# Projection, attention and expert block on one core: weight loads in quarters, context keys before the last q chunk, and the first up products inside the output projection

### Which function is being tuned?

```python
# B, L, DM = 8, 112, 512; T = 375 context rows; 16 q heads, 4 kv heads of 128
# 8 experts, top 2, inner size 352, and one shared expert of 704
def block(x, ctx, g_xattn, g_ffn, ...):
    x = x + tanh(g_xattn) * attn(layernorm(x), ctx)
    return x + tanh(g_ffn) * ffn(layernorm(x))

def attn(x, ctx):
    q, k, v = x @ wq, x @ wk, x @ wv
    k_ctx, v_ctx = ctx @ wk_ctx, ctx @ wv_ctx
    q, k, k_ctx = rms(q, qn), rms(k, kn), rms(k_ctx, kn)   # per head
    q, k = rope(q), rope(k)                                # not k_ctx
    K, V = cat([k_ctx, k]), cat([v_ctx, v])                # 375 + 112 keys
    scores = q @ K.T / sqrt(128) + mask                    # causal on the 112
    return (softmax(scores) @ V) @ wo

def ffn(X):
    s = sigmoid(X @ gate_w.T)
    idx = top2(s + router_bias); w = s[idx] / sum(s[idx])
    routed = sum_e w_e * ((silu(X @ W1[e]) * (X @ W3[e])) @ W2[e])
    return routed + (silu(X @ sw1.T) * (X @ sw3.T)) @ sw2.T
```

### What was edited?

1. `wqkv` chunks and the first context are loaded as four quarters each, spread over the row stores of a chunk. The split of the third chunk's weights is moved to the end of the k chunk.
2. The q rows' square sums are taken by ScalarE (four activations with an accumulator each) in place of one activation and a VectorE reduction.
3. The context is split one chunk earlier; the three context key products of batch 0 go ahead of the last q chunk, and their norms are worked during it. Two value tiles follow that chunk, the third goes into the attention's second step. In the last chunk VectorE takes the rope's addition from GpSimd for four tiles.
4. The first q rows, the mask and three quarters of the q factors are loaded before the projections' block ends.
5. In the output projection a tile's products are cut in half and the transposition of the tile before stands between the halves; both `keep_busy` at its end go, and the first half of shared tile 0 (24 matmuls by `first_up`, two lots of 12) stands there.
6. In the last stage the split of tile 0 is gone, TensorE starts with the second half of tile 0, the last fold of the logits follows it, the first silu is put ahead of the sigmoid, and the first expert's weight load also waits for `h_done` 2.

```diff
@@ self_projections @@
-                        if t == (2 if m == 0 else 1):
+                        if m not in (2, NCH - 1) and t == (2 if m == 0 else 1):
                             weight(m + 1, 1 - par, k + par)
-                        if m == NCH - 1 and t == 3:
+                        if m == NCH - 2 and t == 3 or m == NCH - 1 and t == 1:
                             weight(m + 2, par, k + 1)
+                        if m == NCH - 1 and t < NCT:
+                            act.wait_ge(tiles["kproj"], t + 1)
...
-                            nc.scalar.activation(sq[buf][:], src, ACT.Square).then_inc(squared, 1)
+                            for h in range(4):
+                                nc.scalar.activation(sq[buf][:, h, :], src[:, h, :], ACT.Square, accum_out=ss[par][:, t, h:h + 1]).then_inc(summed, 1)
...
-                        nc.vector.tensor_reduce(ss[par][:, t, :], sq[buf][:], AX.X, ALU.add).then_inc(summed, 1)
+                        if m == NCH - 1 and t >= LATE:
...
+                            nc.vector.tensor_tensor(qo[buf][:], ra[buf][:], rb[buf][:], ALU.add).then_inc(roped_late, 1)
+                    if kind == "k":
+                        weight(m + 2, par)
...
-                context_keys()
...
                 def chunk(m, par, k, kind):
+                    if m == NCH - 1:
+                        for t in range(NCT):
+                            context("k", t)
...
-                pe.wait_ge(wlo, NCH + 1 + KT)
-                for n, bank in enumerate(early):
...
+                context("v", 0)
+                pe.wait_ge(mul_b, (NQ * NTT + NPB) * 2)
+                context("v", 1)
@@ attention: order of the first batch @@
             start()
-            for p in users0[:6]:
-                piece(0, 0, *p)
             first_q()
-            for p in users0[6:]:
+            for p in turns0:
                 piece(0, 0, *p)
...
+                    if b == 0 and g == 0 and h == 1:
+                        project(0, "v", NCT - 1)
@@ out_projection, TensorE @@
                 def step(n, par, k):
+                    if n == 2:
+                        x2t(0, 0)
                     if has(n, 0):
                         pe.wait_ge(olo, n - 1)
                         pe.wait_ge(x1_set, n - 1)
-                        heads(par, HEAD_ORDER)
-                    if not has(n, 1):
-                        keep_busy(nc, c, banks[7], 10)
-                    x2t(n - 2, par)
+                        heads(par, HEAD_ORDER[:NH // 2])
+                    else:
+                        first_up(0)
+                    x2t(n - 1, 1 - par)
+                    if has(n, 0):
+                        heads(par, HEAD_ORDER[NH // 2:])
+                    if n >= 3:
+                        folded(n - 3)
...
                 over_steps(pe, step)
-                keep_busy(nc, c, banks[7], 5)
+                first_up(1).then_inc(up["done"], 1)
                 folded(NTT - 2)
@@ shared_and_experts @@
+                pool.wait_ge(h_done, 2)
                 load_expert_up(0)
...
-                split(0)
                 act.wait_ge(lt_done, 1)
...
                 split(1)
+                gate(0, 0)
                 act.wait_ge(lgt, 1)
                 nc.scalar.activation(sc[:], lb[:, 0:NTT * E].rearrange("l (b e) -> l b e", b=NTT), ACT.Sigmoid).then_inc(sigm, 1)
...
-                split(0)
                 split(1)
+                gated(0, 0)
                 pick_both()
-                gated(0, 0)
                 gates()
...
                 turned_logits(nc, lb, x2h, x2l, gwhl, NTT - 1).then_inc(lt_done, 1)
-                pe.wait_ge(lt_read, 1)
-                fold_logits(nc, lb, turned, fold, NTT - 1).then_inc(lgt, 1)
...
-                    for s in range(2):
+                    for s in range(0 if j else 1, 2):
...
+                        if n == 1:
+                            pe.wait_ge(lt_read, 1)
+                            fold_logits(nc, lb, turned, fold, NTT - 1).then_inc(lgt, 1)
+                        if n == 2:
+                            count_pairs()
```

More of the change, by code:

```diff
@@ L178, in build @@
                              (("css", (NCT, NKV)), ("csr", (NKV,)), ("crk", (NCT, NKV)))]
-            for name in ("ctx_in", "ctx_his", "ctx_los", "kproj", "vproj", "csquared", "csummed", "cadded", "cpowered", "kscaled", "kself_in"):
+            for name in ("ctx_in", "ctx_his", "ctx_los", "kproj", "vproj", "csquared", "csummed", "cadded", "cpowered", "kscaled", "kself_in", "q_first_in", "rq_in", "mask_in"):
                 tiles[name] = attn.enter_context(nc.semaphore(name))
-            used, stored = self_projections(nc, io, scratch, banks, c, wch, wcl, tiles)
-            attention(nc, io, scratch, banks, c, wch, wcl, tiles, wo, used, stored)
+            preloaded, used, stored = self_projections(nc, io, scratch, banks, c, wch, wcl, tiles)
+            attention(nc, io, scratch, banks, c, wch, wcl, tiles, wo, preloaded, used, stored)
         x1 = const_sb("x1", [128, NTT, DM])
@@ L206, in build @@
             up = {"raw": [dense_sb(f"up_raw{i}", [128, TB]) for i in range(RING - 1)] + [placed("up_raw2", [128, TB], XG + 2 * DM * 4)],
-                  "in": [ctx.enter_context(nc.semaphore(f"up_in{i}")) for i in range(RING)]}
+                  "in": [ctx.enter_context(nc.semaphore(f"up_in{i}")) for i in range(RING)],
+                  "first": [placed(f"up_first_{m}", [128, KT, 256], i * TB * 4, F32R) for i, m in enumerate(("hi", "lo"))],
+                  "first_hi": ctx.enter_context(nc.semaphore("up_first_his")), "first_lo": ctx.enter_context(nc.semaphore("up_first_los")),
+                  "done": ctx.enter_context(nc.semaphore("h_done"))}
+            assert 2 * TB <= W1
             out_projection(nc, io, scratch, banks, c, x1, x2h, x2l, wo, up, hidden, routed)
@@ L284, in self_projections @@
         cbank, tbank = banks[0:NPB], banks[NPB:NPB + 2]
-        early = [banks[i] for i in FIRST_BANKS]
+        early = {p: banks[i] for p, i in FIRST_PIECES.items()}
         def over_chunks(body):
@@ L323, in _ @@
                     sp.dma_start(wn[i][:], io[name].partition_broadcast(128)).then_inc(consts_in, 16)
-                load(1, 1)
+                for kt in range(KT):
+                    load(1, 1, kt)
                 sp.dma_start(c["wkn"][:], io["kn"].rearrange("(p a) -> p a", a=1)).then_inc(consts_in, 16)
@@ L331, in store_factors, with load_factors @@
                     sp.dma_start(scratch["rq"].rearrange("(t p) h -> p t h", p=128)[:, :, i * REP:(i + 1) * REP], rq[i % 2][:]).then_inc(rq_out[i], 16)
+                def load_factors():
+                    for i in range(NQ - 1):
+                        sp.wait_ge(rq_out[i], 16)
+                    first = slice(0, (NQ - 1) * REP)
+                    sp.dma_start(c["rq"][:].rearrange("l (b h) -> l b h", b=B)[:, :, first],
+                                 scratch["rq"].rearrange("(b l) h -> l b h", b=B)[:, :, first]).then_inc(tiles["rq_in"], 16)
+                    sp.dma_start(mask[:], io["c_mask"]).then_inc(tiles["mask_in"], 16)
                 def chunk(m, par, k, kind):
[L334 to L337, removed]
+                    if m == NCH - 1:
+                        sp.wait_ge(rows_out[0], before(1, 0, 2) * 16)
+                        sp.dma_start(q_first[1][:], scratch["q"][0, at(0, L), :]).then_inc(tiles["q_first_in"], 16)
                     for t in range(NTT):
                         buf = (par + t) % 2
+                        if t == 0 and m < NCH - 1:
+                            sp.wait_ge(wlo, m + KT)
+                        if m < NCH - 1 and t < KT:
+                            load(m + 2, par, t)
+                        if m == NCH - 2 and t >= NTT - KT:
+                            if t == NTT - KT:
+                                sp.wait_ge(wlo, m + 1 + KT)
+                            load(NCH + 1, 1 - par, t - (NTT - KT))
+                        if m == 2 and t >= NTT - KT:
+                            load_context(t - (NTT - KT))
                         if kind == "q":
-                            sp.wait_ge(roped, (m - 1) * NTT + t + 1)
+                            if m == NCH - 1 and t >= LATE:
+                                sp.wait_ge(roped_late, t - LATE + 1)
+                            else:
+                                sp.wait_ge(roped, (m - 1) * NTT + t + 1)
                             dst, src = scratch["q"][at(m - 2, 1), t * 128:(t + 1) * 128, :], qo[buf]
@@ L352, in chunk @@
                             store_factors(m - 3)
+                        if m == NCH - 1 and t == 4:
+                            load_factors()
                 over_chunks(chunk)(sp)
+                sp.dma_start(tiles["k_tok"][0:L, NCT, :, :], scratch["k"][at(0, L), :].rearrange("l (h d) -> l h d", h=NKV)).then_inc(tiles["kself_in"], 16)
+                sp.wait_ge(tiles["ctx_los"], NCT)
+                load_ctx(sp, io, tiles, 1)
                 store_factors(NQ - 1)
```

(114 more changed lines are left out.)

214 lines of the change are left out of this document (130 added, 84 removed).

### What does the profiler show before the change?

How to read it: one execution, slowest core, us unless ns; L and a number is a source line. 1 busy time by engine, 2 the same in 40 slices (tenths; PEclk the granted TensorE clock), 3 DMA queues, 4 the chain that set the end, 5 groups by cost and what they waited for, 6 DMA issues and landing times. The chain is left out here.

```text
span 870.9 us, 13003 instructions
## 1 busy us (share of the span) xinstructions
PE 841.3 (97%) x4356; PEld 708.3 (81%) x4356; DVE 614.9 (71%) x1241; ACT 477.9 (55%) x904; POOL 355.7 (41%) x423
## 2 busy tenths in 40 slices
PE   7999998899999999999999998999899999999998
PEld 5787786688888888888888887788799989999975
DVE  6559896577767666766767785644368599999955
ACT  4473342466666665666666676421241588888840
POOL 2276767535345253535344231000102365554333
PEclk9999999999999999999999999999999999999999
DMA  8325433611312222221210643653122434222426
GB/s 300 114 94 208 158 134 94 179 47 43 96 43 70 73 57 75 57 79 38 79 43 23 168 128 93 178 145 115 66 104 90 145 123 171 74 74 73 149 88 194
DMA packets 70530, 93.20 MB, mean 107 GB/s; under 512 B 30928, under 2 KB 46016, under 8 KB 68416
## 3 DMA queue, kind: packets, MB, share of 16 engines
q1 hardware_dynamic: 60608, 72.42, 26.5%
q0 software_dynamic: 8848, 18.11, 6.8%
q10 hardware_dynamic: 1008, 1.84, 0.6%
HBM read 102.63 MB, written 27.58 MB: 150 GB/s over the span
## 5 line engine op out<-in xcount | busy, mean ns | idle before, releaser
L892 POOL TENSOR_SCALAR probs<-probs,row_inv 112x487 f32<-112x487 f32 x128 | 86.7, 690 | 162.5 <-DVE row_inv L1023 162.5
L958 ACT ACTIVATE probs<-bank,neg_bias,rq 112x487 f32<-112x487 f32 x128 | 97.0, 758 | 65.5 <-DVE neg_bias L1039 65.3
L1030 DVE CUSTOM_DVE_ANT_0 bank<-bank,mask 112x487 f32<-112x487 f32 x128 | 85.2, 665 | 5.0 <-PE bank L216 4.3
L1013 DVE TENSOR_TENSOR p_t_lo<-bank,p_t_hi 125x448 fp32r<-125x448 f32 x128 | 79.0, 617 | 11.5 <-ACT p_t_hi L935 10.0
L935 ACT ACTIVATE p_t_hi<-bank 125x448 fp32r<-125x448 f32 x128 | 69.2, 541 | 19.8 <-PE bank L1118 19.8
L214 PE MATMUL bank<-wctx_hi,ctx_t_hi 128*125 128x512 f32 x192 | 78.2, 407 | 1.1 <-DVE k_tok L981 0.7
L1118 PEld LDWEIGHTS bank<-ident,probs 112*125 112x125 f32 x512 | 72.0, 188 | 5.3
L215 PE MATMUL bank<-wctx_lo,ctx_t_hi 128*125 128x512 f32 x192 | 76.0, 396 | 0.0
L216 PE MATMUL bank<-wctx_hi,ctx_t_lo 128*125 128x512 f32 x192 | 75.7, 394 | 0.0
L1118 PE MATMUL bank<-ident,probs 112*125 112x112 f32 x512 | 74.4, 271 | 0.0
L1894 DVE TENSOR_TENSOR expert_up_lo<-expert_raw,expert_up_hi 128x1408 fp32r<-128x1408 f32 x42 | 67.9, 1616 | 3.7 <-ACT expert_up_hi L1675 3.7
(11 more groups left out here) (260 smaller groups left out, 2271.2 us busy)
## 6 DMA issues: line engine op xcount, KB each, us to landing
wraw<-in_wqkv SPq DMA_DIRECT2D x7, 1024.0 KB, 5.3
q_roped<-q_out SPq DMA_DIRECT2D x28, 256.0 KB, 2.1
attn_t<-o_t SPq DMA_DIRECT2D x32, 224.0 KB, 3.0
q_tok<-q_roped SPq DMA_DIRECT2D x7, 896.0 KB, 5.7
ctx_raw<-in_ctxt SPq DMA_DIRECT2D x8, 750.0 KB, 4.7
expert_rows<-wo_raw SPq DMA_DIRECT2D x21, 256.0 KB, 2.0
shared_hidden<-attn_t SPq DMA_DIRECT2D x4, 1024.0 KB, 9.1
expert_raw<-attn_t SPq DMA_DIRECT2D x3, 1024.0 KB, 6.2
```

The lines of the kernel that those rows point to most:

```text
L892: nc.gpsimd.tensor_scalar(p[:, 0:NKEY], p[:, 0:NKEY], ri[:, col:col + 1], 1.0, ALU.mult, ALU.mult).then_inc(normed, 1)
L958: nc.scalar.activation(Pm[(g % 2) * REP + h][:, 0:NKEY], sbank[h % 2][0:L, 0:NKEY], ACT.Exp, bias=nb[:, col:col + 1], scale=c["rq"][:, bas ...
L1013: nc.vector.tensor_tensor(pT[g % 2][1][:, :, h * L:(h + 1) * L], pbank[h % 2][0:CR, 0:NKT * L].rearrange("r (t l) -> r t l", t=NKT), f32(p ...
L1030: nc.vector.tensor_tensor_reduce(out=scores, in0=scores, in1=mask[:], scale=1.0, scalar=MASKED, op0=ALU.add, op1=ALU.max, accum_out=mx[:, ...
```

### How long did it take before?

| | before |
|---|---|
| median of 3 runs | 874.95 us |
| the profiled run, and its span | 872.71 us, 870.9 us |
| TensorE busy | 841.3 us (97%) |
| VectorE, ScalarE, GpSimd busy | 614.9, 477.9, 355.7 us |
| mean granted TensorE clock | 0.997 of full speed |
| stages, roughly: projections, attention, output projection, shared expert and experts | 0 to 148.9, to 529, to 628, to the end |

### What did the forecast say?

TensorE was taken as the bound, busy for 97% of the span, so time could come only from idle gaps and useless matmuls. 1.6 + 4.5 + 6 - 3 = 9.1 us gave 866 us, range 861.0 to 872.5.

### What happened to the run time?

The edit cost 1.6% of the run time.

The changed kernel takes 889.39 us, the median of four runs (888.03 to 890.15), against 874.8 us for the kernel before on the same chip (873.11 to 875.63, four runs). The ratio is 1.0155 with a 95% interval of 1.0132 to 1.0178: slower by about 14 us. The profiled execution has a span of 886.2 us against 870.9, and a mean granted TensorE clock of 0.988 against 0.997.

The account below looks back on a forecast made before the run.

Parts of the forecast that it names:

- the third chunk: Projections: TensorE's one 1.6 us wait on the first q tile's rope goes, as VectorE loses a weight split and reductions.
- the end of the projections: 3.5 us idle and about 1.2 us at lowered clock covered by norms and two value tiles; 4.5 us saved in all.
- the end of the output projection: Last heads' products to first up product, 12 us: real products and a transposition between half tiles save 6 us.
- a late routing: Last stage: VectorE's routing chain sets it, experts' weights land late and hold ScalarE and silus; gives back 6 us more.
- new waits at the attention's start: Attention's start, within the strongest way to no gain (875 us with the routing): new waits take 3 us.
- the loss of products beside the first softmax: Attention's start: fewer products to hide the first softmax's waits, earlier loads take a little off; within the 4.5 us.
- 3 us given back in the routing: Last stage: TensorE reaches the table products nearly 7 us sooner, VectorE's chain would end after it arrives; 3 us lost.

### Why the forecast of a gain was wrong

The kernel came out 1.55% slower (889.4 us); 866 us had been forecast, with a range from 861 to 872.5.

**The main cause is an issue order that the forecast did not look at.** The forecast added up the third chunk, the end of the projections and the end of the output projection, and put the new weight loads at nothing, without a reason. Its ways to no gain were a late routing and new waits at the attention's start. The term at nothing is the step that failed. The change loads each chunk of weights in four quarters, each quarter issued behind a row store. For the other chunks the split comes later, at the end of the same chunk at the soonest, and TensorE's waits for their lo parts are 0.3 us in all. For the context key weights it is not: they are loaded during the q chunk before the last, and ScalarE and VectorE split them at the fourth tile of that same chunk. The row stores wait for GpSimd's additions, and those for its raising of 28 columns of square sums to the power of minus one half, 6.55 us. So the fourth quarter was issued 12.3 us after the first (114.8 against 102.5), ScalarE waited 14.5 us in order with all later squares behind it, TensorE waited 8.6 us and then lost another 2.6 us at 1.2 GHz. With these four quarters issued together at the chunk's start and nothing else changed, the kernel took 877.7 us, a ratio of 1.0019 (1.0002 to 1.0036) where the whole change had 1.0155: that takes back 11.9 us of the loss, give or take some 2.5 by the two intervals. GpSimd's power still took 6.55 us and the context key products still stood ahead of the last q chunk, so neither of these is the cause by itself.

**The third chunk.** The forecast had the 1.6 us wait for a rope go, as a weight split and the reductions left VectorE. That step failed. The wait is 2.2 us in three places, 1.1 us in this chunk and the rest in the next, and with the four late quarters issued together it was still 2.1. In the changed kernel VectorE itself waits there for GpSimd, whose additions wait for row stores to free their buffer (the one at 68.18 for a store of key rows):

```profile
68.18 1.29 POOL L442 TENSOR_TENSOR q_out<-rope_a,rope_b 128x512 f32<-128x512 f32 x1 [0.90 <-DMA k_roped<-k_out]
69.50 0.32 SPq L382 DMA_DIRECT2D q_roped<-q_out  x1
69.58 0.69 DVE L649 TENSOR_TENSOR rope_a<-bank,cosw 128x512 f32<-128x512 f32 x1 [0.84 <-POOL q_out L442]
...
70.94 2.61 POOL L442 TENSOR_TENSOR q_out<-rope_a,rope_b 128x512 f32<-128x512 f32 x2 [1.47 <-DVE rope_b L651]
72.26 0.32 SPq L382 DMA_DIRECT2D q_roped<-q_out  x1
72.33 0.69 DVE L649 TENSOR_TENSOR rope_a<-bank,cosw 128x512 f32<-128x512 f32 x1 [1.40 <-POOL q_out L442]
...
73.83 0.47 PE L218 MATMUL bank<-w_hi,xt_hi 128*128 128x512 f32 x1 [1.06 <-DVE rope_b L651]
```

An engine with less work was no longer what the rope waited for. This was read from the traces and not run by itself.

**The end of the projections and the attention's start.** 4.5 us were forecast to be won: 3.5 us of idle and the half clock behind it, and it was said that the loss of products beside the first softmax was covered by that sum. The first half is right: the wait behind the block's end fell from 3.5 to 0.7 us. The second is a step that failed: the first group of heads now has two lots of 2.8 us of products ahead of its third scores and nothing behind its fourth. TensorE waited 4.1 us for the second group's q, and its granted clock fell to half again. These windows of the changed kernel show it (us; busy us and instructions of TensorE, its weight loads, VectorE, ScalarE, GpSimd; granted clock, DMA share, GB/s), with rows of its timeline behind them:

```profile
172.00:176.00 4.00, 2.04 (x12) 1.33 (x10) 1.60 (x6) 2.01 (x5) 2.02 (x4) 1.00 0.04 10
176.00:180.00 4.00, 1.88 (x7) 1.68 (x8) 2.72 (x6) 2.24 (x5) 3.83 (x5) 0.62 0.00 0
180.00:184.00 4.00, 4.00 (x12) 3.08 (x10) 2.10 (x6) 0.85 (x2) 1.66 (x3) 0.53 0.68 221
184.00:188.00 4.00, 3.83 (x26) 3.09 (x24) 2.30 (x6) 2.02 (x5) 1.23 (x2) 1.00 0.07 29
...
178.12 1.18 PE L1191 MATMUL bank<-ident,probs 112*125 112x112 f32 x4 [4.08 <-DVE q_t_lo L1070]
...
180.32 0.63 PE L218 MATMUL bank<-wctx_hi,ctx_t_hi 128*125 128x512 f32 x1
180.75 0.63 PE L219 MATMUL bank<-wctx_lo,ctx_t_hi 128*125 128x512 f32 x1
...
184.00 0.39 PE L218 MATMUL bank<-wctx_hi,ctx_t_hi 128*125 128x512 f32 x1
184.23 0.39 PE L219 MATMUL bank<-wctx_lo,ctx_t_hi 128*125 128x512 f32 x1
```

With the old order of that group put back, on top of the context key quarters issued together, the kernel took 875.3 us (ratio 0.9996); with two value splits put ahead of the first q split instead, 876.4 us (1.0003); with both, a ratio of 0.9992, no more than the order alone gives within its interval. So this start gave back what the block's end had won, and about 2 us of that hang on the order, by medians whose intervals overlap. Waits for the keys' and the third value tile's lo parts stay in these traces; what they cost was not run. By ratios, the kernel with only the quarters put right stands at 1.0019 and the last two stages alone at 0.9992: the projections and the attention's start then cost some 2 us, within noise of nothing, where 6.1 us had been forecast to be won.

How much of the 5.4 us lost here in the trace is the change's own is not certain. From the attention's first matmul to the second batch's keys the kernel before took 31.8 us, and two kernels with its very attention took 33.9 and 38.1 us.

The matmuls behind these waits can be held against the Trainium skill, "TensorE: Matmul & The Clock Gate", section "Wait — 56ns, not 53.3ns?", which has back-to-back matmuls of 512 columns start 426.7 ns apart at the lower clock and 215.7 ns at the higher. The lower clock agrees: products of 512 columns started 0.43 us apart from 180.3 us on. At the higher clock they started 0.23 us apart here (184.00 and 184.23), somewhat more than the page's figure.

**The last two stages.** 6 us were forecast to be won in the output projection and 3 us given back in the routing. From the last transposition of probabilities to the last block's start the changed kernel takes 100.4 us against 98.7, with 5.0 us of up products moved in (24 at 0.206 us): 3.2 us won. That is no more than the 15 matmuls of no use had taken: 2.5 and 1.4 us of busy time in two lots, with 0.6 us of waits beside them up to the block's end, where the changed kernel has 0.8 us. So this term was sized at nearly double. That the block change and the transpositions hold the rest is read from the traces and was not run. From the last block's start to the first expert product it takes 56.4 us against 58.7, with 5.0 us of products gone: 2.7 us given back. The 3 us of that term were near, but by luck, as its place was wrong: TensorE did not wait at the table products (679.9) but 21.5 us sooner (658.4), at the second half of the shared expert's second tile, and its granted clock fell to 0.78 and 0.79 in the two stretches of 4 us from 656 us on. The bank for that half comes free with a product on VectorE, which needs a silu that stands on ScalarE behind the down weights' split and a table load, as this timeline of the changed kernel shows:

```profile
650.92 0.22 ACT L1837 ACTIVATE scores<-bank 128x56 f32<-128x56 f32 x1 [0.87 <-PE bank L1273]
652.88 2.35 ACT L1839 ACTIVATE down_hi<-expert_raw 128x2560 fp32r<-128x2560 f32 x1 [1.74 <-DMA expert_raw<-in_sw2t]
655.13 0.61 ACT L1840 ACTIVATE down_hi<-expert_raw 64x512 fp32r<-64x512 f32 x1
655.76 1.28 ACT L1828 ACT_TABLE_LOAD   x1
657.06 0.54 ACT L1828 ACTIVATE wo_raw<-bank 128x448 f32<-128x448 f32 x1
...
658.39 0.74 PE L218 MATMUL bank<-x2t_hi,up_hi 128*128 128x448 f32 x1 [2.06 <-DVE shared_hidden L1904]
...
679.89 1.64 PE L2126 MATMUL bank<-expert_up_hi,expert_up_lo 128*128 128x66 f32 x14
```

From the first expert product to the end the changed kernel loses another 1.3 us. TensorE's waits there for the lo parts of the experts' hidden rows are 3.2 us in three places, where they were 1.5 us in one; the forecast had no term for them.

With the last two stages of the change alone the kernel took 875.2 us, a ratio of 0.9992 (0.9977 to 1.0007). With the down split moved behind that silu as well the ratio was 0.9984 (0.9969 to 0.9998), and in the trace the waits for the shared expert's products fell from 3.3 to 1.5 us; the times do not separate the two.

The first silu ahead of the sigmoid adds one table load, three in place of two. The Trainium skill, "ScalarE: Activation LUTs", section "What ACT_TABLE_LOAD costs", states 1283 ns for the load and about 1380 ns of drain for each switch. The load agrees (1.28 us); the drain is not seen here, as the silu starts 0.02 us after its table load ends, and the load 0.02 us after the operation before it.

### What carries over to other kernels?

When a load is cut into parts and the parts are spread over a loop, write down for each part who must have it and when: a part issued behind another engine's work inherits all that this engine waits for, and a consumer that splits the whole in program order waits for the last part with everything behind it. Check most closely the one iteration in which the consumer stands in the same iteration as the loads. When matmuls are moved out of a stretch limited by latency, the room that they filled comes back as a wait there, and with it the half clock; count both.

### What did the runs show of the hardware?

GpSimd's power of 128x28 took 4.8 us in all three of its places in the kernel before (80.7, 99.0 and 119.8 us). In the changed kernel it took 6.53 and 6.55 us in the first two places (81.8 and 102.7 us) and 4.81 us in the third (133.3 us), and so it did in the four variants that have its projections. The length of that operation is no constant, and row stores hung on it; what makes it longer is open.

The same instructions of the attention took different times in different programs and executions. From the attention's first matmul to its last transposition of probabilities the kernel before took 381.2 us, the kernel with its projections and attention untouched 383.2 us, and the one with the down split moved as well 387.6 us. Nearly all of it arises in the first batch: the second batch's own keys are turned at 180.7, 182.6 and 187.0 us. In the last of the three TensorE waited 2.0 us for a load of q rows, which the others did not, and 3.4 us for a context split, where the others waited 0.4 and 0.8 us. Differences of a few us between single traces are therefore not put down to an edit here unless the timed runs or a wait that names it bear them out.
